# Second-order attention: transposed scores, and a division behind the value product

### What is the reference?

```python
def _L2_attn_ref(hidden_states, Wq, Wk, Wv, Wo):
    N_HEADS, FEAT, HEAD_DIM = (16, 16, 64)
    CHUNK = 128
    EPS = 1e-12
    def taylor_exp(x):
        ...
        return jnp.concatenate([ones, x / rrd, x2 / rd], axis=-1)
    ...
    qf = taylor_exp(q)
    kf = taylor_exp(k)
    ...
    mask = jnp.tril(jnp.ones((CHUNK, CHUNK), qf.dtype))
    def step(carry, xs):
        S, z = carry
        qi, ki, vi = xs
        attn = jnp.einsum('bhid,bhjd->bhij', qi, ki) * mask
        num = jnp.einsum('bhij,bhje->bhie', attn, vi) + jnp.einsum('bhid,bhde->bhie', qi, S)
        den = attn.sum(-1) + jnp.einsum('bhid,bhd->bhi', qi, z)
        yi = num / (den[..., None] + EPS)
        ...
    ...
    return y @ Wo.T
x = _layernorm(x + _L2_attn_ref(x, L2_attn_Wq, L2_attn_Wk, L2_attn_Wv, L2_attn_Wo), axis=-1)
```

### Which lines change?

Keys are now on the partitions of the scores (k is the weight, q is moved), so the squared, masked scores are used directly as weights of the value product, with no transpose. The value product moves v, which has a 65th column of ones per head, so its last column is the row sum. VectorE adds the tiny constant, takes reciprocals and multiplies the products out of PSUM into SBUF; GpSimd has only the layer norm's part left. The divided outputs, 64 columns of two heads at a time, are transposed (8 per sequence, where before it was 16) and copied out by ScalarE for the output projection. All four v projections of a pair are made one pair ahead. The order of heads in the output weights changes to match. (Mask `upper` is the transposed `lower`.)

```diff
     if p["kind"] == "lines":
-        items = 6 if p["taylor"] else 4
-        n.update(proj_ps=items, proj_ev=items, s_ps=2, s_read=4, p_sum=4, p_rec=4, p_norm=4, t_ps=8, t_ev=8,
-                 pv_ps=4, o_ev=4, o_ps=1)
         del n["z_ready"]
         if p["taylor"]:
-            n.update(s_mask=4, p_eps=4)
+            n.update(proj_ps=6, proj_ev=6, cleared=1 / 16, s_ps=2, s_read=4, s_mask=4, pv_ps=4, p_eps=2, p_rec=2,
+                     o_norm=2, t_ps=4, t_ev=4, o_ps=1)
         else:
-            n.update(s_max=4, p_exp=4, fold_ps=1 / 16, fold_ev=1 / 16, ctx_in0=24, ctx_in1=24)
+            n.update(proj_ps=4, proj_ev=4, s_ps=2, s_read=4, p_sum=4, p_rec=4, p_norm=4, t_ps=8, t_ev=8,
+                     pv_ps=4, o_ev=4, o_ps=1, s_max=4, p_exp=4, fold_ps=1 / 16, fold_ev=1 / 16, ctx_in0=24,
+                     ctx_in1=24)
             del n["ctx_in"]
...
+        SUMMED = 65
+        SERIES_BANKS = ((0, 7), (7, 14), (14, 16))
+        class SeriesBuffers:
+            def __init__(self):
+                at = [0]
+                def cut(n):
+                    at[0] += n
+                    assert at[0] <= ARENA
+                    return arena[:, at[0] - n:at[0]]
+                self.q = cut(2 * 4 * P).rearrange("p (s c e t) -> p s c e t", s=2, c=2, e=2)
+                self.k = cut(4 * P).rearrange("p (c e t) -> p c e t", c=2, e=2)
+                self.v = cut(2 * 2 * HEADS * SUMMED).rearrange("p (j e h n) -> p j e h n", j=2, e=2, n=SUMMED)
+                self.probs_t = cut(2 * HEADS * P).rearrange("p (r h t) -> p r h t", r=2, t=P)
+                self.den, self.rec = (cut(HEADS) for _ in range(2))
+                self.o = cut(HEADS * 64).rearrange("p (h n) -> p h n", n=64)
+                self.o_t = cut(2 * 8 * P).rearrange("p (r c t) -> p r c t", r=2, t=P)
+                self.s = psum_all[:, 0:4 * BANK].rearrange("p (h t) -> p h t", t=P)
+                self.sums = psum_all[:, 4 * BANK:7 * BANK].rearrange("p (b n) -> p b n", b=3)[:, :, 0:7 * SUMMED]\
+                    .rearrange("p b (h n) -> p b h n", n=SUMMED)
+        def series_items(i, e):
+            if i + 1 == batch // 2:
+                return []
+            return [("v", i + 1, c) for c in range(4)] if e else [("k", i + 1, 0), ("q", i + 1, 0)]
+        SERIES_FIRST = [("k", 0, 0), ("q", 0, 0)] + [("v", 0, c) for c in range(4)]
+        def pe_series(eng, l):
+            after, b = afters[l], SeriesBuffers()
+            groups = batch // 2
+            used = dict(zt=0, items=0, outs=0)
+            def shared_bank():
+                eng.wait_ge(sem["zt_ready"], after["zt_ready"](0, used["zt"]))
+                eng.wait_ge(sem["proj_ev"], after["proj_ev"](0, used["items"]))
+                eng.wait_ge(sem["tail_read"], after["tail_read"](0, used["outs"]))
...
+            def scores(n):
+                j, e = n // 2, n % 2
+                eng.wait_ge(sem["s_read"], after["s_read"](0, 2 * n))
+                eng.wait_ge(sem["t_ev"], after["t_ev"](0, max(2 * (n - 1), 0)))
+                eng.wait_ge(sem["proj_ev"], after["proj_ev"](0, 2 if j == 0 else 6 * j + 2))
+                for c in range(2):
+                    for s in range(2):
+                        for g in range(4):
+                            rows, h = slice(32 * g, 32 * g + 32), 4 * g + 2 * c + s
+                            ins = eng.matmul(b.s[:, h, :], b.k[rows, c, e, :], b.q[rows, s, c, e, :],
+                                             start=True, stop=True)
+                ins.then_inc(sem["s_ps"], 1)
+            def values(n, half):
+                j, e = n // 2, n % 2
+                eng.wait_ge(sem["s_mask"], after["s_mask"](0, 2 * n + half + 1))
+                if half == 0:
+                    eng.wait_ge(sem["proj_ev"], after["proj_ev"](0, 6 * j + 6))
+                    eng.wait_ge(sem["cleared"], after["cleared"](0, 1))
+                    eng.wait_ge(sem["o_norm"], after["o_norm"](0, n))
+                for h in range(8 * half, 8 * half + 8):
+                    ins = eng.matmul(b.sums[:, h // 7, h % 7, :], b.probs_t[:, n % 2, h, :], b.v[:, j % 2, e, h, :],
+                                     start=True, stop=True)
+                ins.then_inc(sem["pv_ps"], 1)
+            def transposes(n):
+                eng.wait_ge(sem["o_norm"], after["o_norm"](0, n + 1))
+                if n + 1 < batch:
+                    eng.wait_ge(sem["s_read"], after["s_read"](0, 2 * (n + 1) + 1))
+                eng.wait_ge(sem["t_ev"], after["t_ev"](0, 2 * n))
+                for half in range(2):
+                    for c in range(4):
+                        h = 8 * half + 2 * c
+                        ins = eng.transpose(psum[half][:, c * P:(c + 1) * P],
+                                            b.o[:, h:h + 2, :].rearrange("p h n -> p (h n)"), ident)
+                    ins.then_inc(sem["t_ps"], 1)
+            def output(i, e):
+                n = 2 * i + e
+                eng.wait_ge(sem["t_ev"], after["t_ev"](0, 2 * n + 2))
+                if e == 0:
+                    shared_bank()
+                for c in range(8):
+                    ins = eng.matmul(psum[7][:, e * P:(e + 1) * P], b.o_t[:, n % 2, c, :],
+                                     weight(l, "wo")[:, c * P:(c + 1) * P], start=(c == 0), stop=(c == 7))
+                if e:
+                    ins.then_inc(sem["o_ps"], 1)
+                    used["outs"] += 1
+            transposed_x(0)
+            transposed_x(1)
+            for item in SERIES_FIRST[0:2]:
+                project(*item)
+            scores(0)
+            for item in SERIES_FIRST[2:6]:
+                project(*item)
+            for n in range(batch + 1):
+                i, e = n // 2, n % 2
+                items = series_items(i, e) if n < batch else []
+                if n + 1 < batch:
+                    scores(n + 1)
+                if e and items:
+                    project(*items[0])
+                if n < batch:
+                    values(n, 0)
+                if items:
+                    project(*items[e])
+                if n < batch:
+                    values(n, 1)
+                if items:
+                    project(*items[1 + e])
+                if e == 0 and i:
+                    output(i - 1, 0)
+                    output(i - 1, 1)
+                if n < batch:
+                    transposes(n)
+                if e and items:
+                    project(*items[3])
+                if e and i + 2 < groups:
+                    transposed_x(i + 2)
+        def act_series(eng, l):
+            after, b = afters[l], SeriesBuffers()
+            groups = batch // 2
+            seen = dict(items=0)
...
+                if what == "v":
+                    ins = eng.activation(b.v[:, j % 2, c // 2, c % 2 * 8:c % 2 * 8 + 8, 0:64],
+                                         psum[7][:, :].rearrange("p (h n) -> p h n", n=64), ACT.Copy)
+                elif what == "k":
+                    ins = eng.activation(b.k[:, :, :, :], both, ACT.Copy)
+                else:
+                    for s in range(2):
+                        ins = eng.activation(b.q[:, s, :, :, :], both, ACT.Identity,
+                                             scale=const("halves")[:, s:s + 1])
+                ins.then_inc(sem["proj_ev"], 1)
+            def squares(n, half):
+                hs = slice(8 * half, 8 * half + 8)
+                eng.wait_ge(sem["s_ps"], after["s_ps"](0, n + 1))
+                if n >= 2:
+                    eng.wait_ge(sem["pv_ps"], after["pv_ps"](0, 2 * (n - 2) + half + 1))
+                eng.activation(b.probs_t[:, n % 2, hs, :], b.s[:, hs, :], ACT.Square, bias=1.0, scale=0.25)\
+                   .then_inc(sem["s_read"], 1)
+            def transposed(n, half):
+                eng.wait_ge(sem["t_ps"], after["t_ps"](0, 2 * n + half + 1))
+                eng.wait_ge(sem["o_ps"], after["o_ps"](0, n // 2))
+                eng.activation(b.o_t[:, n % 2, 4 * half:4 * half + 4, :],
+                               psum[half][:, :].rearrange("p (c t) -> p c t", c=4), ACT.Copy)\
+                   .then_inc(sem["t_ev"], 1)
...
+            for n in range(batch):
+                i, e = n // 2, n % 2
+                items = series_items(i, e)
+                if n + 1 < batch:
+                    squares(n + 1, 0)
+                if e and items:
+                    projected(*items[0])
+                if n + 1 < batch:
+                    squares(n + 1, 1)
+                if items:
+                    projected(*items[e])
+                    projected(*items[1 + e])
+                transposed(n, 0)
+                transposed(n, 1)
+                if e and items:
+                    projected(*items[3])
+                if e and i + 2 < groups:
+                    transposed_x(i + 2)
+        def dve_series(eng, l):
+            after, b = afters[l], SeriesBuffers()
+            def masked(n, half):
```

(119 more changed lines are left out.)

### What does the profiler show before the change?

The page is one execution under the profiler, slowest core; times in us unless marked ns, Lnnn a source line. Parts: engine busy times, 40 slices in busy tenths (PEclk is TensorE's granted clock), DMA queues, the critical chain, the costliest instruction groups (busy, mean ns, idle before and its releaser), DMA issues.

```text
span 3536.2 us, 87092 instructions
## 1 busy us (share of the span) xinstructions
PE 2919.0 (83%) x33512; PEld 2238.3 (63%) x33512; DVE 2193.8 (62%) x6213; ACT 1446.7 (41%) x2804; POOL 1301.0 (37%) x1385
## 2 busy tenths in 40 slices
PE   5886999869998898888879996698899877968592
PEld 4665677647766586666666664476677656856471
DVE  2555677758877544554667776445886674476544
ACT  2332444324443253343335563244666533513140
POOL 3554222320002622532223334623743325361635
PEclk9998999979999899999989998798999977988696
DMA  7000000000000231000010000221000012311232
GB/s 258 3 3 10 2 2 2 15 11 5 6 4 36 64 95 46 23 6 3 26 61 10 10 10 24 68 72 51 22 1 1 4 57 84 95 33 36 68 103 69
DMA packets 135437, 132.74 MB, mean 38 GB/s; under 512 B 25728, under 2 KB 113792, under 8 KB 134016
## 3 DMA queue, kind: packets, MB, share of 16 engines
q1 hardware_dynamic: 118656, 93.60, 8.3%
q0 software_dynamic: 16384, 33.59, 3.3%
HBM read 69.45 MB, written 57.67 MB: 36 GB/s over the span
## 4 chain that ended last, share of the span: by engine, by line
PE 62%; DVE 16%; ACT 10%; issue 7%; POOL 3%; DMA 1%; SPq 0%; DVEq 0%; ACTq 0%; POOLq 0%
PE banks L735 8%; ACT arena L1601 6%; DVE arena L1624 4%; PE banks L1405 4%; PE banks L1418 4%; PE banks L756 4%; PE banks L1375 4%; PE banks L1423 3%; PE banks L1892 3%; PE banks L1831 3%; PE banks L1863 2%; PE banks L745 2%; POOL xd L1257 2%; PE banks L1881 2%; PE banks L2474 2%
## 5 line engine op out<-in xcount | busy, mean ns | idle before, releaser
L1624 DVE TENSOR_REDUCE arena<-banks 128x16 f32<-128x2048 f32 x128 | 289.4, 2261 | 285.3 <-PE banks L1405 285.3
L2124 POOL TENSOR_TENSOR arena<-arena 128x1024 f32<-128x1024 f32 x128 | 249.5, 1956 | 290.5 <-DVE arena L2082 290.4
L735 PE MATMUL banks<-weights,arena 128*128 x1120 | 331.5, 414 | 0.1
L1601 ACT ACTIVATE arena<-banks 128x1024 f32<-128x1024 f32 x256 | 248.1, 1021 | 185.8 <-PE banks L1423 185.8
L1634 DVE RECIPROCAL arena<-banks 128x256 f32<-128x256 f32 x128 | 223.4, 1748 | 130.9 <-PE banks L1464 70.5
L949 POOL DMA_INDIRECT a_state<-yd,a_state x192 | 188.5, 982 | 226.8 <-DMA yd<-a_state 172.9
L845 ACT ACTIVATE arena<-banks 128x256 f32<-128x256 f32 (+2 forms) x320 | 124.3, 388 | 360.3 <-PE banks L735 359.3
L2394 POOL TENSOR_TENSOR t_var_eps<-t_meanvar,eps 128x2 f32<-128x2 f32 (+1 forms) x132 | 26.7, 202 | 597.6 <-DVE t_meanvar L2385 597.5
L1175 DVE TENSOR_TENSOR arena<-arena,banks 128x176 f32<-128x176 f32 (+2 forms) x240 | 102.2, 426 | 225.9 <-ACT arena L845 220.6
L2271 POOL TENSOR_TENSOR var_eps<-meanvar,eps 128x4 f32<-128x4 f32 (+1 forms) x80 | 16.1, 201 | 567.4 <-DVE meanvar L2249 547.3
L756 PE MATMUL banks<-weights,arena 128*128 (+2 forms) x1440 | 218.3, 279 | 2.3 <-ACT a_state L857 1.7
(11 more groups left out here) (308 smaller groups left out, 7108.0 us busy)
## 6 DMA issues: line engine op xcount, KB each, us to landing
arena<-xd SPq DMA_DIRECT2D x320, 64.0 KB
xd<-zeros SPq DMA_DIRECT2D x4, 4352.0 KB, 28.2
yd<-a_state SPq DMA_DIRECT2D x120, 128.0 KB
yd<-arena SPq DMA_DIRECT2D x40, 128.0 KB
weights<-in_w_L_ffn SPq DMA_DIRECT2D x1, 4372.5 KB, 13.4
weights<-in_w_L_ffn SPq DMA_DIRECT2D x1, 3076.0 KB, 10.5
xd<-x_state,arena POOLq DMA_INDIRECT x192, 2.2
a_state<-yd,a_state POOLq DMA_INDIRECT x192, 2.6
```

The costliest lines, as they stand in the source:

```text
L735: ins = eng.matmul(dst, b.xt[:, k % 2, :], w[:, bass.ds(at + n * inner, inner)], start=True, stop=True)
L1601: eng.activation(b.p[:, n % 2, gs, :, :], b.s[:, gs, :, :], ACT.Exp, scale=p["scale"])\
L1624: eng.tensor_reduce(b.max[:, n % 2, :].rearrange("p (g s) -> p g s", g=4)[:, :, 0:4], b.s[:, :, :, :], AX_X, ALU.max).then_inc(sem["s_max" ...
L2124: eng.tensor_tensor(probs, probs, bcast(b.rec[:, n % 2, hs], 2, P), ALU.mult)\
```

### What were the times without the change?

| what | value |
|---|---|
| time, median of 3 runs | 3536.63 us (3535.5 to 3536.75) |
| the profiled execution's own time | 3537.89 us |
| its span | 3536.2 us |
| granted TensorE clock, mean | 0.919 of full speed |
| busy, whole span: TensorE, VectorE, ScalarE, GpSimd | 2919.0, 2193.8, 1446.7, 1301.0 us |
| busy from 2600 to 2700 us (in the stage): TensorE, VectorE, ScalarE, GpSimd | 92.50, 70.11, 65.52, 38.89 us |
| granted clock from 2600 to 2700 us | 1.00 |

### What happened to the run time?

Slower: a run takes 1.2% more time than it did.

The changed kernel took 3578.62 us (median of 6 runs, 3576.32 to 3582.74); the kernel before 3536.58 us (6 runs, 3535.5 to 3536.75). The ratio is 1.0122, with a 95% interval of 1.0109 to 1.0135: slower by 42 us, or 1.2%. The profiled execution of the changed kernel took 3576.14 us, with a span of 3574.4 us, 38.2 us above the span before.

A forecast was written before the change was run, and what follows sets the result against it. TensorE was taken to bound the second-order stage: 0.7 us more work plus about 3.5 us more waits, 4.2 us a pair, times 16 is 67 us, less 7 for the ends, gives 3597 us, range 3555 to 3630.

The forecast's parts named there:

- TensorE sets the pace: Steady second-order stage: TensorE busy 92.5%, one pair per 22.03 us; work taken off the other engines is not on the path.
- The price of the value product: Value product on TensorE: 64 passes a pair, bound by weights at 107 to 125 ns, not 68; 2.5 to 3.6 us more.
- The saving: TensorE in each pair: 16 of 32 transposes removed, worth 2.3 us.
- TensorE's own work: Dearer value passes less the transposes saved: TensorE's work grows by about 0.7 us a pair.
- what the waits add: TensorE's waits in each pair: about 3.5 us more against the present idle share.
- the transposes behind the division: Odd sequences: transposes follow a division of some 2.6 us, covered only by one 1.1 us projection; 1.6 us lost.
- the output behind q's copies: Output products wait until q's two copies of 684 ns have left the shared bank; 1.6 us.
- the transposed input behind v's copy: The next transposed input waits for the last v copy; 0.9 us.
- against the present idle share: Comparison of the new waits with TensorE's existing idle time: about 3.5 us more a pair.
- a shorter drain and fewer collisions at the start: The stage's two ends: an estimated 7 us taken off the 67 us for 16 pairs.
- The rival: Experiments' rival: the rise is full weight loads; a removed wait returns at the next semaphore, under 5 us less; no chance given.

### Why was the prediction nearly right?

The kernel became slower, as forecast, by 42 us where 60 was forecast; the measured time, 3578.62 us, lies in the range of 3555 to 3630.

That TensorE sets the pace, so that the relief of the other engines is worth nothing in the steady pairs, was right. GpSimd, ScalarE and VectorE fell to 4%, 42% and 40% busy in the steady stretch, and a pair of sequences still took 25.40 us where it had taken 22.03.

The price of the value product was right. It was argued from the expert gate, whose passes load full 128x128 weights, move nine columns and take 125 ns, that a pass with the probabilities as weights would be bound by loading them, at 107 to 125 ns in place of 68. It took 120 ns by busy time, and 108 from start to start within half a sequence (1.73 us for 16). With half of the weight columns and the same 65 columns moved, a pass took 71 ns and the kernel 42 us less. At 128 weight columns a pass took 125 ns with nine columns moved, 120 with 65 and 123 with 128: up to there weight columns, not moved columns, are what is paid for. The lower bound of 107 ns had no row behind it. The Trainium skill, in "TensorE: Matmul & The Clock Gate", section "LDWEIGHTS (loading the stationary operand)", says that a load's time goes by the number of its columns, not by its rows, and gives columns over 1.2 in ns, which is 107 ns for 128 columns and 53 ns for 64. The trace agrees in kind: loads kept TensorE's weight side busy 120 ns each at 128 columns and 63 ns at 64, 10 to 13 ns above the Trainium skill's figure.

The saving was right: 16 transposes fewer in a pair were worth 2.5 us (4.6 to 2.1), against 2.3 forecast; the rest is that those left took 134 ns each in place of 144. So TensorE's own work grew by 0.8 us by these two prices, and by 1.0 us by the busy shares, where 0.7 was forecast.

The step that was off is what the waits add. Three were named: the transposes behind the division (1.6 us forecast, 1.16 measured; the division itself took 1.98 us where its seven instructions were put at 2.6, though seven times the 423 ns that were named make 3.0), the output behind q's copies (1.6 and 1.56), the transposed input behind v's copy (0.9 and 0.73). A fourth was missed: the next scores wait 0.78 us for the copies of the transposed outputs, which now stand in the scores' banks. Together 4.1 us were named and 4.0 us of idle time measured, so that the total came out is luck: what was put too high is as large as what was missed. The error was in the comparison: "against the present idle share" the prediction put 3.5 us more, but TensorE already stood idle 7.5% of 22.03 us, 1.7 us in a pair, so its own 4.1 us make 2.4 us more, and 2.4 were measured. That is 1.1 us a pair too much.

The whole period grew by 3.37 us where 4.2 was forecast, which is 13 us over 16 pairs. The other part of the miss is the two ends: 7 us were set off for a shorter drain and fewer collisions at the start, but 16 times 3.37 is 54 us and the stage grew by 35.9, so 18 us came off. Of these, 10 are three pairs that were charged as steady ones but fall into the fill (up to the first output) and the drain (from the 14th output on). The collisions at the start did go, 5.9 us that the first pairs had lost before, and one output at a lower clock took 1.6 of them. The drain grew, by 2.3 us, where it was to shrink. The fill shrank by 5.9 us, and that is luck: TensorE's granted clock there was 0.50 to 0.69 for 30 us in the trace before and 0.83 to 1.00 in the trace after, which by an estimate from the chains is worth 7 us, so no gain of the change is shown there. The other way, 6 of the 42 us lie outside the stage or between executions: the two traces show 35.9 us in the stage.

The main cause of the measured outcome is that the new order leaves TensorE waiting, 4.0 us in a pair where it had been 1.7, after the value product's weight loads (3.3 us more) had already used up what the transposes saved (2.5 us). With the wait for the division taken away the kernel took 26 us less, with the output moved to a bank of its own 22 us less, and with both 3522.99 us, 0.4% below the kernel before, at value products as dear as in the changed kernel. Cheaper weight loads would have cancelled the rise too, as the kernel with half of the weight columns shows (3535.53 us, the time of the kernel before within the noise, with 4.0 us of waits a pair as they were). The rival, that such waits come back at the next semaphore, fell: in the steady pairs the two gains (1.28 and 1.64 us) add exactly to the 2.92 us of both. The kernel without the division's wait transposes a constant, so it prices the wait; it isn't a version that could be used.

The kernel with both waits gone gained some 10 us more than the two single edits together, which lies within the spread of the runs. One trace of each shows the same, with the stage at 414.4 us in the changed kernel, 402.4 without the division's wait, 394.4 with the output in its own bank and 372.0 with both: 12, 20 and 42 us less. There it is not in the steady pairs and, within 2 us, not in the drain, but in the fill (45.2, 53.5, 49.6 and 47.6 us) and in outputs at a lower clock (one, two, none, none). In the longest fill the granted clock was 0.50 for 20 us. Whether the medians differ for that reason isn't shown.

### What carries over to other kernels?

Turning a product around changes what is paid: with few moved columns the weight load sets the pace (here 120 ns a pass at 128 weight columns, 71 ns at 64), so count weight columns per pass before counting arithmetic. A reduction and division behind a product is cheap work on an idle engine, but it is latency between two products of the busy engine, and it costs what no independent product covers. A bank shared by projections and outputs serialises product, copy and next product; price the copies that lie between two uses, and subtract the idle time that is there already. Where two traces differ at the start of a stage, read the granted clock of both before giving the difference to the change.

### What did the runs show of the hardware?

VectorE's masked add of 128x1024 (the same operation, before and after) took 1713 ns on average in the kernel before, and up to 5360 ns where it overlapped GpSimd's multiplications (one ran from 2523.4 to 2528.8 us, two multiplications from 2523.9 to 2527.7 us). With those gone it took 1217 ns, and at most 1227 ns, although GpSimd still gathered for the experts from 2500 to 2560 us. The long ones stand in the chain of the first pairs before the change.

TensorE's granted clock fell once in the steady stretch of the changed kernel (0.86 from 2640 to 2650 us, and 0.50, which is 1.2 of 2.4 GHz, from 2648 to 2650 us), and one pair's output took 5.44 us in place of 3.81. TensorE had stood 1.6 us just before, as it had before the other steady outputs, where the clock stayed. The clock was at 0.50 from 2450 to 2460 us in the traces of five of the six kernels, and at 0.83 in that of the changed kernel. In the 10 us before, TensorE had stood idle for 1 to 3 us in all six.
